# Edge counts of a graph kernel: carried rows instead of prefix differences, one gather per chunk, out degrees on GpSimd

## The chip, the cores and the metric

The kernel runs on one core of a Trainium2 chip. The time is that of the device, in microseconds, from the first to the last instruction of one execution. Five engines work side by side, each through its own queue in order: TensorE (PE; its weight loads are PEld), VectorE (DVE), ScalarE (ACT), GpSimd (POOL) and SyncE (SP). They wait for one another by semaphores only. Transfers are issued from SP's, ACT's and POOL's queues; gathers by index from POOL's.

## What is computed

3125 nodes with 64 features, 100000 edges sorted by destination, and four graph layers one after the other, each with a residual and a layer norm. The second layer has four attention convolutions, and attention over parallel edges between the same two nodes is what the edge counts serve:

```python
logits = jnp.sum(q[dst] * k[src], axis=-1) / sqrt(d)
m = segment_max(logits, dst); e = exp(logits - m[dst])
a = e / segment_sum(e, dst)[dst]
agg = segment_sum(a[:, None] * v[src], dst)
```

The kernel computes this densely: with n the number of edges from a source s to a destination d, the weight of the pair is exp(q.k + log n), and log 0 is a very negative number. So it needs the 3125 x 3125 table of counts (`logs` after the logarithm), once, in conv 0; conv 1 to 3 and the attention of the last layer read it back. The third layer also needs each node's out degree, the sum of the counts over all destinations, plus one.

## The kernel before

The phases run one after another, with a barrier between: setup, message phase (first layer's edge network), node phase, conv 0 to 3, the third layer (sheaf), the attention layer. Three of them have to do with the counts.

**Setup.** The 782 tiles of 128 edges and the windows of 5 destinations (`ND5`) are merged into 1408 steps (`IT`): in each step one tile of edges meets one window, so a tile that crosses a window's end stands in two steps. `it_tile` holds the tile of each step. For each node, `ends` counts by comparison how many tiles start at or before its window (L323, 25 instructions for each of two bounds), from which `upto` and `upto_before` are made: the rows of the table `prefix` that stand at the end of the node's window and at the end of the window before it.

**Message phase.** 50 blocks of 512 edges per quarter, 44 of which (`CB`) also count. The loop of a block is written out by hand on each engine. GpSimd gathers 16 times 128 source rows (L498). VectorE makes one-hot tiles for 8 steps at a time (`one_hots`, L532), TensorE multiplies them into PSUM tiles `pc` of four steps each (`counts`, L628): a row per (destination in the window, high part of the source), 125 rows, and 128 columns for the low part. Two steps are summed in pairs there. `evict` (L549) adds each pair to the running total of the step before, 256 columns at once, into `sums`, from where SP stores 32 steps a block to `prefix`. So `prefix` is a running total over all steps. An eviction waits for the one before it (semaphore `evicted`). Beside it run the edge network's own steps: `along` spreads destination rows (L557, L560), `add` (L567) waits for the gathered rows, and `scans` (L571, L573) wait for ScalarE's third layer. At the end the last running total, folded over the window, gives `out_deg` (L605 to L607, L671).

**Conv 0.** Per chunk of 128 destinations, 25 chunks: GpSimd gathers two rows per node from `prefix`, 12.5 KB each, into `logs` (three buffers) and `before` (two), in `pool_counts`. VectorE subtracts (`vector_counts`, L972), ScalarE takes the logarithm (L978, in two halves), VectorE turns log 0 into the large negative number (`vector_logs`, L984, two halves), SP stores the chunk for the later layers, and VectorE adds it to the scores and takes the maximum (`vector_peak`, L1065). ScalarE's exponential (L1035), TensorE's transposes (L991) and products (L1009) follow, as in conv 1 to 3; VectorE copies every second group of transposes (L1079) and the sums (L1083). In body c the subtraction is that of chunk c + 4, the logarithm that of c + 3 and the maximum that of c + 2.

## Time and profile before

| what | us |
|---|---|
| median of 3 runs (4452.4 to 4463.3) | 4458.3 |
| span of the profiled execution | 4452.2 |
| setup | 0 to 209 |
| message phase, of it counted blocks | 209 to 1277, 229.4 to 1172 |
| node phase | 1277 to 1384 |
| conv 0 | 1384 to 1860 |
| conv 1, 2 and 3 | 1860 to some 2840, 327 each |
| sheaf and attention layers | to 4452 |
| busy: PE 64%, DVE 68%, ACT 29%, POOL 41% | of the span |

The profiled execution is as long as the fastest run. A busy share is a mean over phases that are bound by different engines, so it is read by stretch; the phases' ends are where the engines' first instructions behind each barrier stand. The long rows of the profile are printed below, in the section before the prediction.

### The profile page before, as it was taken

The numbers are of one execution on the slowest core, as the hardware profiler recorded it, in microseconds if no ns is written. First come the engines' busy times: TensorE is split into PE (matmuls) and PEld (weight loads), VectorE is DVE, ScalarE is ACT, GpSimd is POOL, SyncE is SP. The second block draws the span as 40 slices with busy tenths as digits, with TensorE's granted clock in tenths as the row PEclk, the third lists the DMA queues.
The fourth block names the chain that finished last, engine by engine and source line by source line (L and its number), as shares of the span: only waits on it lengthen the run. The fifth ranks groups of instructions, "written<-read, shape, count | busy, mean of one in ns | idle before, by whom it ended". The sixth has DMA issues, their size and how long they took to land. (4 is left out here: it accounts for less than half of the span.)

```text
span 4452.2 us, 59437 instructions
## 1 busy us (share of the span) xinstructions
PE 2841.3 (64%) x19382; PEld 2063.4 (46%) x19382; DVE 3033.7 (68%) x4651; ACT 1270.5 (29%) x1892; POOL 1819.4 (41%) x1799
## 2 busy tenths in 40 slices
PE   1055555555525577699699699516666776771676
PEld 1033333333313344466466466315656665661455
DVE  9477777777532788556466466536777787784796
ACT  0011111111111577345345255101111111110684
POOL 4577777777740122000000000067777777742000
PEclk9977777777656798899899899657777777885798
DMA  5066676666611788334144144034655656541341
GB/s 185 23 154 164 166 178 172 169 164 175 146 38 75 293 328 331 118 144 158 60 153 163 46 158 158 1 74 86 124 115 108 121 115 122 107 88 27 137 166 65
DMA packets 736961, 598.41 MB, mean 134 GB/s; under 512 B 485479, under 2 KB 675748, under 8 KB 713324
## 3 DMA queue, kind: packets, MB, share of 16 engines
q1 hardware_dynamic: 462650, 389.91, 30.9%
q0 software_dynamic: 62880, 140.49, 11.1%
q10 hardware_dynamic: 211282, 66.03, 6.2%
q8 instruction: 92, 1.51, 0.1%
q14 instruction: 57, 0.47, 0.0%
HBM read 395.62 MB, written 200.61 MB: 134 GB/s over the span
## 5 line engine op out<-in xcount | busy, mean ns | idle before, releaser
L498 POOL DMA_INDIRECT ms_got_s<-table_src,ms_st_src x782 | 797.7, 1020 | 246.9 <-issue 237.7
L1582 POOL DMA_INDIRECT sh_got_s<-sheaf_src,sh_st_src x782 | 771.2, 986 | 243.3 <-issue 238.0
L1065 DVE CUSTOM_DVE_ANT_0 c_xs<-c_pa,c_logs 128x1024 f32<-128x1024 f32 (+1 forms) x400 | 379.2, 968 | 190.3 <-PE c_pa L1172 111.5
L126 POOL DMA_INDIRECT spread<-dst_tab,first_idx x25 | 24.2, 970 | 1129.7 <-DVEq L100 1122.3
L1009 PE MATMUL c_pa<-c_esT,c_v 128*64 128x128 f32 (+1 forms) x5000 | 398.8, 286 | 87.7 <-DVE c_esT L1079 59.8
L1764 PE MATMUL sh_pin<-ident,sh_term 128*128 128x128 f32 x3200 | 412.8, 296 | 22.2 <-DVEq L1680 22.2
L1764 PEld LDWEIGHTS sh_pin<-ident,sh_term 128*128 128x128 f32 x3200 | 410.6, 213 | 23.3 <-DVEq L1680 23.3
L1009 PEld LDWEIGHTS c_pa<-c_esT,c_v 128*64 128x64 f32 (+1 forms) x5000 | 277.2, 138 | 225.8 <-issue 119.3
L1172 PE MATMUL c_pa<-c_kT,c_q_st 64*128 64x512 f32 (+1 forms) x800 | 343.0, 550 | 43.3 <-DVE c_peaks L1065 27.7
L991 PE MATMUL c_pa<-ident,c_xs 128*128 128x128 f32 x2500 | 367.7, 285 | 0.0
L1035 ACT ACTIVATE c_xs<-c_xs,c_neg 128x1536 f32<-128x1536 f32 x200 | 317.8, 1589 | 57.2 <-DVE c_neg L1074 57.0
L628 PE MATMUL ms_pc<-ms_hot_l,ms_hot_x 128*125 128x256 bf16 (+1 forms) x1408 | 204.6, 305 | 200.2 <-DVE ms_hot_l L532 200.1
L1175 PE MATMUL c_pa<-c_kT,c_q_st 64*128 64x512 f32 x600 | 325.3, 652 | 0.0
L628 PEld LDWEIGHTS ms_pc<-ms_hot_l,ms_hot_x 128*125 128x125 bf16 x1408 | 167.9, 176 | 327.3 <-issue 326.9
L549 DVE TENSOR_TENSOR ms_sums<-ms_pc,ms_sums 125x256 f32<-125x256 f32 x704 | 297.9, 423 | 27.7 <-DVE ms_run_max L573 9.6
L1029 ACT ACTIVATE c_esT<-c_pa 128x512 f32<-128x512 f32 (+1 forms) x400 | 203.7, 513 | 370.3 <-PE c_pa L991 369.7
L991 PEld LDWEIGHTS c_pa<-ident,c_xs 128*128 128x128 f32 x2500 | 274.5, 142 | 70.7 <-issue 70.5
L1079 DVE COPY c_esT<-c_pa 128x512 f32<-128x512 f32 x300 | 206.8, 689 | 135.9 <-PE c_pa L991 135.7
L1780 PE MATMUL sh_pout<-ident,sh_run 128*128 128x128 f32 x400 | 85.6, 353 | 241.8 <-ACT sh_out_t L1843 241.8
L1675 DVE TENSOR_TENSOR sh_term<-sh_got_s,sh_pin 128x2048 f32<-128x2048 f32 x104 | 230.9, 2282 | 0.9
L1172 PEld LDWEIGHTS c_pa<-c_kT,c_q_st 64*128 64x128 f32 x800 | 138.7, 193 | 184.4 <-issue 134.0
L1695 DVE TENSOR_TENSOR_SCAN sh_run<-sh_cont,sh_run,sh_pin 128x512 f32<-128x512 f32 x100 | 128.0, 1280 | 106.5 <-PE sh_pin L1764 102.8
(368 smaller groups left out, 5118.4 us busy)
## 6 DMA issues: line engine op xcount, KB each, us to landing
c_logs<-logs SPq DMA_DIRECT2D x75, 1562.5 KB, 6.5
prefix<-ms_sums SPq DMA_DIRECT2D x44, 1792.0 KB
logs<-c_logs SPq DMA_DIRECT2D x25, 1562.5 KB, 7.1
at_logs<-logs SPq DMA_DIRECT2D x25, 1562.5 KB
runs<-ms_out_t ACTq DMA_DIRECT2D x200, 128.0 KB
sh_cont<-cont SPq DMA_DIRECT2D x100, 256.0 KB
sums<-sh_out_t ACTq DMA_DIRECT2D x100, 256.0 KB
ms_seq<-in_dst_seq SPq DMA_DIRECT2D x200, 64.1 KB
```

Of the source, the lines that this page charges most:

```text
L498: pool.indirect_dma_start(got_s[u][:, i, q, :], None, dram["table_src"], bass.IndirectOffsetOnAxis(st_src[u][:, i, q:q + 1].bitcast(U32), ...
L549: dve.tensor_tensor(sums[u][:, at:at + 2, :], pc[j % 4][0:ND5 * HI, 2 * g:2 * g + 2, :], base.to_broadcast([ND5 * HI, 2, LOW]), ALU.add).t ...
L628: ins = pe.matmul(pc[j % 4][0:ND5 * HI, i:end, :], hot_x[k % 2][:, 4 * h + i, 0:ND5 * HI], hot_l[k % 2][:, 4 * h + i, :].rearrange("p (o n ...
L991: ins = pe.transpose(self.pa[0:m, 4 + g % 3, P * j:P * j + P], self.xs[i % self.ring][:, P * k:P * k + m], ident)
L1009: ins = pe.matmul(self.pa[lo:lo + F, 7, 0:P], self.v[0:m, k, :], self.esT[0:m, k, :], start=(k < 2), stop=(k >= NC - 2), tile_position=(0, ...
L1035: act.activation(part, part, ACT.Exp, bias=self.neg[i % self.unroll][:, 0:1], accum_out=self.parts[:, ds(c * 2 + h, 1)]).then_inc(self.exp ...
L1065: dve.tensor_tensor_reduce(xs[:, lo:lo + m], scores(b, lo, m), logs[:, lo:lo + m], 1.0, -3e38, ALU.add, ALU.max, self.peaks[:, b:b + 1]).t ...
L1172: ins = pe.matmul(pa[:, 2 * (b % 2), 0:min(m, SW)], q[0:F, :], kT[0:F, lo:lo + min(m, SW)], start=True, stop=True, tile_position=(0, 0))
L1175: ins = pe.matmul(pa[:, 2 * (b % 2) + 1, 0:m - SW], q[F:P, :], kT[F:P, lo + SW:lo + m], start=True, stop=True, tile_position=(F, 0))
L1582: pool.indirect_dma_start(got_s[r][:, 4 * i + k, :], None, dram["sheaf_src"], bass.IndirectOffsetOnAxis(st_src[u][:, i, k:k + 1].bitcast(U ...
L1675: s.mark(dve.tensor_tensor(terms[k][:, :, :].rearrange("p t (a h) -> p t a h", a=4), got_s[r][:, :, 2 * H16 + H16 * b:2 * H16 + H16 * (b + ...
L1764: ins = pe.matmul(pin[j % 2][:, P * (i % 4):P * (i % 4) + P], term[:, 4 * i + 2 * k:4 * i + 2 * k + 2, :].rearrange("p t f -> p (t f)"), k ...
```

## The change

Three things change.

First, the counts are reset where a new window begins. The two steps of a pair are no longer added on TensorE, and each of the 1408 steps has an eviction of its own, of 128 columns: the row of the step before, times `carry`, plus the step's counts. `carry` is one where the step's tile is the tile after that of the step before (the window goes on) and zero where it is the same tile (a new window begins); setup makes it from `it_tile` with eleven small matmuls, a copy and a subtraction. A row of `prefix` is then the count of its own window.

Second, conv 0 therefore gathers one row per node, `upto`. The subtraction, the `before` buffers, `upto_before`, the 25 comparisons for it and the zero row of `prefix` go. `logs` has four buffers in conv 0 instead of three.

Third, the out degrees: GpSimd adds every chunk of counts to `total` (128x3125), 25 times; at the end of conv 0 TensorE sums `total` over its partitions (25 matmuls against a column of ones), and VectorE adds one, ahead of the mean.

```diff
@@ setup
+            pe.wait_ge(copied, 1)
+            tiles = pp[:, :, :].rearrange("p b n -> p (b n)")
+            for g in range(IG):
+                ins = pe.matmul(tiles[0:ND5 * HI, P * g:P * g + P], it_tile[:, g:g + 1].to_broadcast([P, ND5 * HI]),
+                                keep["ident"][:, :], start=True, stop=True)
+            ins.then_inc(stepped, 1)
...
-            for k, op in enumerate((ALU.is_le, ALU.is_lt)):
-                for c in range(NC):
-                    s.do(dve.tensor_scalar(hits[:, 0:T2 - 1], head_win[:, 1:T2], node_win[:, c:c + 1], None, op, ALU.add,
-                                           accum_out=ends[:, k, c:c + 1]))
+            for c in range(NC):
+                s.do(dve.tensor_scalar(hits[:, 0:T2 - 1], head_win[:, 1:T2], node_win[:, c:c + 1], None, ALU.is_le, ALU.add,
+                                       accum_out=ends[:, c:c + 1]))
...
+            dve.wait_ge(stepped, 1)
+            tiles = pp[0:ND5 * HI, :, :].rearrange("p b n -> p (b n)")
+            s.do(dve.tensor_copy(keep["carry"][:, 1:IT], tiles[:, 0:IT - 1]))
+            s.mark(dve.tensor_tensor(keep["carry"][:, 1:IT], tiles[:, 1:IT], keep["carry"][:, 1:IT], ALU.subtract))
             dve.wait_ge(got_rows, 16 * 2 * NC)
@@ message phase, evict
-                    for g in range(2):
-                        at = 4 * j + 2 * g
-                        dve.wait_ge(evicted, 2 * (PB * b + j) + g + 8)
-                        base = sums[u][:, at - 1:at, :] if at else sums[1 - u][:, 4 * PB - 1:4 * PB, :]
-                        dve.tensor_tensor(sums[u][:, at:at + 2, :], pc[j % 4][0:ND5 * HI, 2 * g:2 * g + 2, :],
-                                          base.to_broadcast([ND5 * HI, 2, LOW]), ALU.add).then_inc(evicted, 1)
+                    for g in range(4):
+                        at = 4 * j + g
+                        dve.wait_ge(evicted, 4 * (PB * b + j) + g + 16)
+                        before = sums[u][:, at - 1, :] if at else sums[1 - u][:, 4 * PB - 1, :]
+                        dve.scalar_tensor_tensor(sums[u][:, at, :], before, keep["carry"][:, ds(b * 4 * PB + at, 1)],
+                                                 pc[j % 4][0:ND5 * HI, g, :], ALU.mult, ALU.add).then_inc(evicted, 1)
...
-                        end = 2 * (i // 2) + 2
-                        ins = pe.matmul(pc[j % 4][0:ND5 * HI, i:end, :], hot_x[k % 2][:, 4 * h + i, 0:ND5 * HI],
-                                        hot_l[k % 2][:, 4 * h + i, :].rearrange("p (o n) -> p o n", o=1)
-                                        .to_broadcast([P, end - i, LOW]), start=(i % 2 == 0), stop=(i % 2 == 1))
+                        ins = pe.matmul(pc[j % 4][0:ND5 * HI, i, :], hot_x[k % 2][:, 4 * h + i, 0:ND5 * HI],
+                                        hot_l[k % 2][:, 4 * h + i, :], start=True, stop=True)
@@ conv 0
+        def gather(c):
+            if c >= n:
+                pool.wait_ge(self.peaked, (c - n + 1) * NS)
+                pool.wait_ge(self.stored[c % n], 16 * (c // n))
+            pool.indirect_dma_start(self.logs[c % n][:, :], None, self.prefix_d,
+                                    bass.IndirectOffsetOnAxis(upto[:, c:c + 1].bitcast(U32), 0)).then_inc(self.upto_in[c % n], 16)
+
+        def add(c):
+            pool.wait_ge(self.upto_in[c % n], 16 * (c // n + 1))
+            pool.wait_ge(self.counted, c)
+            pool.tensor_tensor(self.total[:, 0:N], self.total[:, 0:N], self.logs[c % n][:, 0:N], ALU.add).then_inc(self.counted, 1)
+
+        for c in range(n):
+            gather(c)
+        pool.wait_ge(self.cleared, 1)
+        for c in range(n):
+            add(c)
+        gather(n)
+        for c in range(n, NC):
+            if c + 1 < NC:
+                gather(c + 1)
+            add(c)
+
+    def tensor_counts(self, pe):
+        pe.wait_ge(self.counted, NC)
         for c in range(NC):
-            gather(c)
-
-    def vector_counts(self, dve, c):
-        dve.wait_ge(self.upto_in[c % self.buffers], 16 * (c // self.buffers + 1))
-        dve.wait_ge(self.before_in[c % 2], 16 * (c // 2 + 1))
-        logs = self.logs[c % self.buffers]
-        dve.tensor_tensor(logs[:, 0:N], logs[:, 0:N], self.before[c % 2][:, 0:N], ALU.subtract).then_inc(self.counted, 1)
+            ins = pe.matmul(self.pa[:, 7, P + c:P + c + 1], self.total[:, P * c:P * c + P], self.ones[:, :], start=True, stop=True)
+        ins.then_inc(self.added_up, 1)
...
                 sm.vector_out(dve, c, i)
-                if l == 0 and sm.has(c + 4):
-                    sm.vector_counts(dve, c + 4)
...
+            if l == 0:
+                dve.wait_ge(sm.added_up, 1)
+                s.mark(dve.tensor_scalar(keep["out_deg"][:, :], pa[:, 7, P:P + NC], 1.0, None, ALU.add))
             sm.vector_mean(dve, s, agg)
```

On VectorE, half of an eviction call in the message phase before: `pc` are the counts in PSUM, `sums` the rows; the register and ISA rows set addresses and the values that are waited for.

```order
L541 ISA
L544 REGISTER_ALU
L547 ISA
L549 TENSOR_TENSOR ms_sums0<-ms_pc0,ms_sums1 125x256
L547 REGISTER_ALU
L549 TENSOR_TENSOR ms_sums0<-ms_pc0,ms_sums0 125x256
```

And the same place after the change:

```order
L546 ISA
L549 REGISTER_ALU
L552 ISA
L554 ISA
L554 SCALAR_TENSOR_TENSOR ms_sums0<-ms_sums1,carry,ms_pc0 125x128
L552 REGISTER_ALU
L554 ISA
L554 SCALAR_TENSOR_TENSOR ms_sums0<-ms_sums0,carry,ms_pc0 125x128
L552 REGISTER_ALU
L554 ISA
L554 SCALAR_TENSOR_TENSOR ms_sums0<-ms_sums0,carry,ms_pc0 125x128
```

Two operations have become four (three are shown), each with one more row for the address of its `carry` column.

On VectorE, the end of a body of conv 0 and the start of the next, before:

```order
L1071 TENSOR_REDUCE c0_neg2<-c0_peaks 128x1
L1074 TENSOR_SCALAR c0_neg2<-c0_neg2 128x1
L984 SCALAR_TENSOR_TENSOR c0_logs0<-c0_logs0 128x1589
L1083 COPY c0_sums<-c0_pa 128x128
L972 TENSOR_TENSOR c0_logs1<-c0_logs1,c0_before0 128x3125
L1079 COPY c0_esT<-c0_pa 128x512
```

And after:

```order
L1076 TENSOR_REDUCE c0_neg2<-c0_peaks 128x1
L1079 TENSOR_SCALAR c0_neg2<-c0_neg2 128x1
L989 SCALAR_TENSOR_TENSOR c0_logs3<-c0_logs3 128x1589
L1088 COPY c0_sums<-c0_pa 128x128
L1084 COPY c0_esT<-c0_pa 128x512
```

The subtraction is gone, and nothing has moved into its place.

On GpSimd, the start of conv 0 before:

```order
L958 DMA c0_logs0<-prefix,upto 128x3200
L962 DMA c0_before0<-prefix,upto_before 128x3200
L958 DMA c0_logs1<-prefix,upto 128x3200
L962 DMA c0_before1<-prefix,upto_before 128x3200
L958 DMA c0_logs2<-prefix,upto 128x3200
L962 DMA c0_before0<-prefix,upto_before 128x3200
```

And after:

```order
L954 DMA c0_logs3<-prefix,upto 128x3200
L960 TENSOR_TENSOR c0_total<-c0_total,c0_logs0 128x3125
L960 TENSOR_TENSOR c0_total<-c0_total,c0_logs1 128x3125
L960 TENSOR_TENSOR c0_total<-c0_total,c0_logs2 128x3125
L960 TENSOR_TENSOR c0_total<-c0_total,c0_logs3 128x3125
L954 DMA c0_logs0<-prefix,upto 128x3200
L954 DMA c0_logs1<-prefix,upto 128x3200
L960 TENSOR_TENSOR c0_total<-c0_total,c0_logs0 128x3125
L954 DMA c0_logs2<-prefix,upto 128x3200
```

The second gather is gone; from then on a gather and an addition alternate, the addition of a chunk behind the gather of the next one.

## Rows read from the trace of the kernel before

**Rows 1.** Stretches: length, busy us of PE, PEld, DVE, ACT, POOL, clock, DMA.
```profile
229.40:1172.00 942.60, 546.36 (x2555) 362.65 (x2556) 729.32 (x1320) 164.34 (x262) 727.01 (x708) 0.76 0.67 167
1488.00:1813.00 325.00, 245.82 (x1941) 160.07 (x1942) 278.24 (x372) 234.70 (x283) 67.01 (x40) 0.92 0.81 311
```

**Rows 2.** Groups of GpSimd, 229.4 to 1172: busy, mean ns; idle before, releasers.
```profile
L498 POOL DMA_INDIRECT ms_got_s<-table_src,ms_st_src x708 | 727.4, 1027 | 215.8 <-issue 214.0 <-PE ms_p L650 1.8
```

**Rows 3.** Groups of VectorE, 229.4 to 1172.
```profile
L549 DVE TENSOR_TENSOR ms_sums<-ms_pc,ms_sums 125x256 f32<-125x256 f32 x704 | 297.9, 423 | 27.7 <-DVE ms_run_max L573 9.6
...
L571 DVE TENSOR_TENSOR_SCAN ms_run_sum<-ms_cont,ms_run_sum,ms_p 128x512 f32<-128x512 f32 x44 | 56.3, 1280 | 58.7 <-ACT ms_p L692 58.7
L560 DVE TENSOR_TENSOR_SCAN ms_of_dst<-ms_cont,ms_of_dst,ms_pd 128x512 f32<-128x512 f32 x44 | 56.3, 1280 | 88.7 <-PE ms_pd L617 88.7
...
L567 DVE TENSOR_TENSOR ms_hin<-ms_p,ms_of_dst 128x512 f32<-128x512 f32 x44 | 30.4, 691 | 22.8 <-PE ms_p L650 22.8
```

**Rows 4.** Groups of VectorE in conv 0, 1513 to 1813.
```profile
L972 DVE TENSOR_TENSOR c_logs<-c_logs,c_before 128x3125 f32<-128x3125 f32 x20 | 68.3, 3413 | 7.0 <-DMA c_before<-prefix,upto_before 7.0
L1079 DVE COPY c_esT<-c_pa 128x512 f32<-128x512 f32 x60 | 41.2, 687 | 8.9 <-PE c_pa L991 8.9
...
L1083 DVE COPY c_sums<-c_pa 128x128 f32<-128x128 f32 x19 | 5.3, 281 | 0.0
```

**Rows 5.** Group of ScalarE in conv 0, 1513 to 1813.
```profile
L978 ACT ACTIVATE c_logs<-c_logs,c_tiny 128x1536 f32<-128x1536 f32 (+1 forms) x40 | 61.8, 1592 | 64.8 <-DVE c_logs L972 64.8
```

**Rows 6.** Groups of VectorE over the whole span; L323 and L1919 take a per-partition scalar.
```profile
L323 DVE TENSOR_SCALAR_CACHE_REDUCE su_hits<-su_head_win,su_node_win 128x781 f32<-128x781 f32 x50 | 51.4, 1028 | 1.8
...
L1293 DVE TENSOR_SCALAR h<-c_xs 128x1600 f32<-128x1600 f32 x4 | 4.0, 994 | 0.1
...
L1919 DVE TENSOR_SCALAR sn_part<-x,sn_coeff 128x400 f32<-128x400 f32 x4 | 1.4, 422 | 0.0
```

**Rows 7.** Timeline of VectorE in setup: start, length, idle before and releaser.
```profile
147.00 3.49 DVE L333 TENSOR_TENSOR su_below<-su_rows,nid 128x3200 f32<-128x3200 int32 x1 [4.14 <-DMA su_rows<-in_dst_tiles,su_bound_idx]
```

**Rows 8.** Timeline of VectorE, an eviction call and what follows it.
```profile
308.81 1.79 DVE L549 TENSOR_TENSOR ms_sums<-ms_pc,ms_sums 125x256 f32<-125x256 f32 x4
310.52 0.67 DVE L532 TENSOR_TENSOR ms_hot_x<-ms_iota,cell 128x1008 bf16<-128x1008 bf16 x1
```

**Rows 9.** Timeline of VectorE, the first block that does not count.
```profile
1182.39 0.69 DVE L567 TENSOR_TENSOR ms_hin<-ms_p,ms_of_dst 128x512 f32<-128x512 f32 x1 [8.27 <-PE ms_p L650]
```

**Rows 10.** Timeline of VectorE in conv 0, ahead of the bodies and in the first.
```profile
1454.83 3.42 DVE L972 TENSOR_TENSOR c_logs<-c_logs,c_before 128x3125 f32<-128x3125 f32 x1 [7.03 <-DMA c_before<-prefix,upto_before]
...
1481.12 3.42 DVE L972 TENSOR_TENSOR c_logs<-c_logs,c_before 128x3125 f32<-128x3125 f32 x1 [4.17 <-DMA c_before<-prefix,upto_before]
...
1492.54 1.75 DVE L984 SCALAR_TENSOR_TENSOR c_logs<-c_logs 128x1536 f32<-128x1536 f32 x1
...
1496.51 1.82 DVE L984 SCALAR_TENSOR_TENSOR c_logs<-c_logs 128x1589 f32<-128x1589 f32 x1
```

**Rows 11.** Groups of GpSimd over the whole span.
```profile
L225 POOL IOTA su_tile_no<- 128x782 int32 x1 | 0.8, 770 | 0.0
...
L222 POOL TENSOR_SCALAR_AFFINE_SELECT ident<-ident 128x128 f32<-128x128 f32 x1 | 0.3, 282 | 0.3 <-POOL ident L219 0.3
```

**Rows 12.** Timelines of GpSimd and VectorE in conv 0.
```profile
1496.48 0.94 POOL L958 DMA_INDIRECT c_logs<-prefix,upto  x1 [17.45 <-DVE c_peaks L1065]
1497.72 1.42 POOL L962 DMA_INDIRECT c_before<-prefix,upto_before  x1 [0.30 <-issue]
...
1513.45 3.42 DVE L972 TENSOR_TENSOR c_logs<-c_logs,c_before 128x3125 f32<-128x3125 f32 x1 [0.99 <-DMA c_before<-prefix,upto_before]
...
1514.39 3.28 POOL L962 DMA_INDIRECT c_before<-prefix,upto_before  x1 [0.30 <-issue]
```

**Rows 13.** Timeline of TensorE at the end of conv 0.
```profile
1836.05 5.79 PE L1017 MATMUL c_pa<-c_fold,c_sums 128*128 128x64 f32 x50 [0.38 <-DVE c_sums L1083]
```

More of the change, by code:

```diff
@@ L668, in _ @@
             loop(pe, body)
-            pe.wait_ge(dv, 3)
-            pe.wait_ge(act1, NB)
-            pe.matmul(p1[:, 0:HI], sums[1][:, 4 * PB - 1, :], fold[:, :], start=True, stop=True).then_inc(folded, 1)
         @block.scalar
@@ L876, in __init__ @@
         self.l, self.ring, self.buffers, self.unroll, self.ahead, self.counts = l, ring, buffers, unroll, ahead, counts
[L877 removed]
+        assert unroll % ring == 0 and (counts or unroll % buffers == 0) and unroll <= 4
         self.logs_d = dram["logs"].rearrange("(c p) s -> c p s", p=P)
@@ L892, in __init__ @@
             self.tiny = ph.sb("tiny", [P, 1])
-            self.before = [ph.sb(f"before{u}", [P, NP]) for u in range(2)]
+            self.total, self.ones = ph.sb("total", [P, NP]), ph.sb("ones", [P, 1])
             self.prefix_d = dram["prefix"]
+            self.cleared, self.added_up = ph.sem("cleared"), ph.sem("added_up")
             self.counted, self.logged, self.evened = (ph.sem(n) for n in ("counted", "logged", "evened"))
             self.upto_in = [ph.sem(f"upto_in{k}") for k in range(buffers)]
-            self.before_in = [ph.sem(f"before_in{u}") for u in range(2)]
             self.stored = [ph.sem(f"stored{k}") for k in range(buffers)]
@@ L1106, in conv_phase @@
         gain, offset = ph.sb("gain", [P, F]), ph.sb("offset", [P, F])
-        sm = Softmax(nc, ph, dram, l, ring=3, buffers=3, unroll=3, ahead=2, counts=(l == 0))
+        sm = Softmax(nc, ph, dram, l, ring=3, buffers=3 if l else 4, unroll=3, ahead=2, counts=(l == 0))
         mid, square, agg = (t[:, 0:NC * F].rearrange("p (c f) -> p c f", f=F) for t in sm.xs)
@@ L1233, in _ @@
             if l == 0:
-                for c in range(3):
-                    sm.vector_counts(dve, c)
                 for c in range(2):
```

60 lines of the change are left out of this document (23 added, 37 removed).

## The prediction

> **What bounds the kernel now.** I read the table of stretches first, then what each engine waits for in the two stretches that the change touches, then single blocks in order of time. The change works in setup, in the message phase and in conv 0; the rest, 2185 to 4452 us among it, keeps its instructions and is taken as unchanged.
>
> The 44 counted blocks of the message phase take 942.6 us, 21.42 us each [rows 1]. GpSimd gathers there almost without a pause: 727.4 us busy, and of its 215.8 us between gathers 214.0 are its own issue [rows 2]. So GpSimd sets the pace, but narrowly. VectorE waits for gathered rows (the sum in `p1`, L567) only 22.8 us in 44 blocks, 0.52 us a block; its other waits are for TensorE's transposes (L560, 88.7 us) and for ScalarE's last layer (L571, 58.7 us), both inside its own chain [rows 3]. There is 0.5 us of slack a block.
>
> In conv 0 the 300 us from 1513 to 1813 hold 20 chunks (L972 stands there 20 times [rows 4]), 15.0 us each. VectorE is busy 278.2 of the 325 us around them, 12.8 us a chunk, 3.41 of them the subtraction L972; ScalarE is busy 234.7 us, 10.8 a chunk, and idles 64.8 us, 3.2 a chunk, for that subtraction [rows 1, 4, 5]. Conv 0 is bound by VectorE with the subtraction in its chain.
>
> **Setup: nothing.** 25 of the 50 counting instructions of L323 go, at 1.03 us [rows 6], and so do two small ones; a copy and a subtraction of 125x1407 come in, some 1.5 us each at the rate of the other 1x operations. But VectorE already waits 4.1 us for the gathered `su_rows` before it goes on at 147.0 us [rows 7]; it will reach that wait some 24 us earlier and go on when it did. The eleven small matmuls and the zero-row DMA that goes are off that path. If the cover were gone it would be a gain, never a loss.
>
> **Message phase: a loss of 115 us.** An eviction call (8 steps) is now four chained operations of 256 columns: 1.71 us from the first to the next instruction, 424 ns each and some 30 ns from the end of one to the start of the next [rows 3, 8]. It becomes eight of 128 columns, each multiplying the row before by a per-partition scalar, each waiting for the one before it. Half the columns do not halve the price. The copies of 512 and 128 columns out of PSUM take 687 and 281 ns, 1.05 ns a column [rows 4]; so 128 columns less leave 424 - 134 = 290 ns, and eight with their gaps come to 8 x 290 + 7 x 30, less the 80 ns by which the next instruction starts early, 2.45 us: 0.74 us more a call. That is the lower bound. The upper one has the price of a per-partition scalar: L1919, with one, takes 422 ns for 400 columns, where L1293 without one takes 994 for 1600; at the slope of L1293 (0.53 ns a column above the 150 ns that the PSUM copies have beside their columns) L1919 would take 361, so the scalar costs some 60 ns; L323, also with one, has 1028 - 781 x 1.05 = 208 ns of fixed time against 150 [rows 4, 6]. With 58 ns a piece the call is 2.91 us, 1.20 more. I take the upper bound, because two rows of different operations agree on it. The address of the scalar costs two register instructions per operation; I count nothing, since they fit behind the operation before, as those of the present calls do, and up to 0.1 us each if they don't.
>
> Four calls a block: + 4.8 us. What waits give back: the gather wait, 0.5; of the wait for ScalarE (mean 1.33 us [rows 3]) 1.1, since the third call stands right ahead of it; of the 2.0 us for the transposes 0.4, as the eight counting matmuls ahead of them shrink from 384 to 256 columns a pair. That leaves + 2.8 us: VectorE's block is 24.2 us, above GpSimd's 21.4, and VectorE sets the pace. 44 x 2.8 = 123 us. In exchange GpSimd is ahead when counting stops, and the first block after, where VectorE now waits 8.27 us for rows [rows 9], gets them in time: - 8. Queued behind the longer calls are the next one-hots and with them TensorE's counts, and `staged`, for which GpSimd now waits. The final fold (L605 to L607) lies beside ScalarE's last stores: nothing. Sum: + 115 us; with the lower bound 0.74, + 3.0 - 0.5 - 0.9 - 0.4 = 1.2 a block, + 53 - 8 = + 45 us.
>
> **Conv 0: a gain of 60 us.** Its start: ahead of the first body VectorE subtracts four chunks, and waits 7.03 us and 4.17 us for their second gathers [rows 10]: 4 x 3.4 + 11.2 = 24.8 us. All this goes, since GpSimd adds and ScalarE takes logarithms while TensorE still makes q, k and v; I count 24.
>
> The steady chunk: without L972 VectorE is busy 9.4 us a chunk, ScalarE 10.8 [rows 1, 4]. ScalarE also has a few short waits for transposes, so I take 11.5 us as the pace if nothing else stood in the way. But GpSimd now adds 128x3125 from two SBUF tiles. Nothing like it is in the trace: the iota of 782 columns takes 770 ns, the affine select of 128 takes 282 [rows 11], so 3.1 to 6.9 us; I take 6.9, since the add reads and writes, as the select does. And GpSimd and VectorE are not independent: where VectorE runs an operation with two SBUF inputs, GpSimd's work stops. The gather at 1514.39 takes 3.28 us, where one at 1496.48 takes 0.94, and ends 0.8 us after the subtraction of 1513.45 + 3.42; the one at 1497.72 ends 0.8 after the L984 of 1496.51 + 1.82 [rows 10, 12]. The add and L984 (two per chunk, both inputs in SBUF) then exclude each other. The order shows how they meet: the peak of a chunk releases the gather and then the add, VectorE's second L984 runs first the add gets in behind it (the gather between them alone takes 0.94), and the first L984 of the next body, some 4 us later, waits until the add ends. The cycle is: second L984 1.8, add 6.9, hand-over 0.2, first L984 to second L984 4.0 (1492.54 to 1496.51 [rows 10], no wait in it): 12.9 us, above ScalarE's 11.5. 21 full chunks x (15.0 - 12.9) = 44 us; the first chunk already loses 2 of the 24 to the add.
>
> That VectorE is held by GpSimd, and not only GpSimd by VectorE, no row shows. The Trainium skill has it as a rule, page "SBUF — State Buffer", section "SBUF: two separate sides": whichever of the two starts first holds the shared port pair for its whole instruction. The Trainium skill, page "GPSIMD Engine Reference", section 3.1, gives 4.497 us for an fp32 add of 2048 columns on GpSimd, by which an estimate for 3125 is 6.9 us and the sum stays as it is.
>
> The end: 25 matmuls over `c_total` and the out degrees stand ahead of the mean. The 50 passes of the fold take 5.79 us [rows 13]; as much again, with VectorE's three small steps no longer beside it: + 6. Sum: - 22 - 44 + 6 = - 60 us. The halved gather traffic is worth nothing of its own: VectorE waits for it only 7.0 us in 20 chunks [rows 4].
>
> **The sum.** + 115 - 60 = + 55. The profiled span is 4452.2 us, the median 4458.3; I add to the median, as the fastest run (4452.4) is the span: 4513 us, said as 4512.
>
> **Rivals.** (A) The scalar is free and the evictions cost 0.74 a call: + 45 - 60 = - 15, 4443 us, faster. For it: no row has this very operation with a scalar; against it, the two rows above. It decides below some 0.85 us a call, where the message phase costs what conv 0 gives. (B) GpSimd's add does not hold VectorE (or lasts 3.1 us and is out before the next L984): the pace is ScalarE's 11.5, 21 x 3.5 = 74 instead of 44, and all 24 at the start: conv 0 - 92, the sum + 23, 4481 us. (A and B) + 45 - 92 = - 47, 4411 us. (C) The evictions are hidden behind GpSimd's gathers, the message phase stays: - 60, 4398 us; against it stand the 0.52 us of slack. (D) The add takes 9 us or more: the cycle is 15.0, conv 0 gives 16, the sum is + 99, 4557 us.
>
> **Chances.** Forecast 0.33, A 0.22, B 0.17, A and B 0.15, D 0.07, C 0.06. The range 4405 to 4540 holds the first three and over half of A and B, 0.81. A measurement can tell 0.2%, 9 us, from no change. Slower: 0.32 + 0.14 (B) + 0.07 (D) + 0.02 (A) = 0.55; faster: 0.14 (A) + 0.15 + 0.06 = 0.35; same: the rest, 0.10.
>
> **What would show it.** The new operation at 0.35 us, counted blocks at 24.2 us with VectorE waiting for no gather and GpSimd waiting for `staged`; at 0.29 us and 22.6, A holds. In conv 0: the add at 6.9 us, the first L984 of a body starting when it ends, ScalarE no longer waiting for `c_logs`, 12.9 us a chunk; at 11.5, B holds. Setup ending where it did. A message block that stays at 21.4 would make the whole prediction wrong.

## The result and the profile after

The changed kernel takes 4665.1 us (median; 4659.6 to 4667.7), the kernel before, measured alongside, 4460.6 (4452.4 to 4463.3). The ratio is 1.0459, 95% interval 1.0444 to 1.0473: slower by 205 us, where 55 had been forecast, and outside the range (4405 to 4540). The profiled execution has a span of 4663.7 us, that of before 4452.2.

The table of stretches shows where the time went. Its columns are the stretch, its length, the busy time and number of instructions of PE, PEld, DVE, ACT and POOL, the granted clock, the DMA share and GB/s; the first row is the 44 counted blocks of the message phase, the second 20 steady chunks of conv 0, both of the kernel after.

```profile
229.20:1436.60 1207.40, 595.84 (x2558) 358.17 (x2559) 918.29 (x2024) 166.32 (x264) 702.13 (x710) 0.59 0.56 131
...
1738.00:1990.00 252.00, 209.19 (x1729) 137.58 (x1727) 228.37 (x311) 213.80 (x256) 166.99 (x38) 0.96 0.70 251
```

The counted blocks have grown from 942.6 us [rows 1] to 1207.4, from 21.4 to 27.4 us each: 265 us lost in this stretch alone. The rest of the message phase and the node phase, up to conv 0's copy of v, is 7.7 us shorter. In conv 0, 60.6 us from that copy to the first `sums` copy have become 43.6; from the third to the 23rd `sums` copy a chunk takes 12.65 us instead of 14.63 (all paces of conv 0 below are taken so); from the last one to the first of conv 1 it is 98.8 us instead of 91.3. Conv 0 has gained 55 us. What follows has the same instructions as before and takes 2534.7 us in this profile, 2525.2 in that of before; in the other runs below it lies between 2528 and 2539, so these 9 us are scatter, not an effect.

The groups of instructions in the counted blocks, kernel after, VectorE and then GpSimd: busy time, mean ns of one, idle time ahead of them and what ended it.

```profile
L554 DVE SCALAR_TENSOR_TENSOR ms_sums<-ms_sums,carry,ms_pc 125x128 f32<-125x128 f32 x1408 | 487.5, 346 | 197.8 <-DVE ms_sums L554 55.6 <-DVE ms_run_max L578 14.6
...
L565 DVE TENSOR_TENSOR_SCAN ms_of_dst<-ms_cont,ms_of_dst,ms_pd 128x512 f32<-128x512 f32 x44 | 56.3, 1279 | 69.7 <-PE ms_pd L618 69.7
L576 DVE TENSOR_TENSOR_SCAN ms_run_sum<-ms_cont,ms_run_sum,ms_p 128x512 f32<-128x512 f32 x44 | 56.3, 1279 | 3.3
...
L572 DVE TENSOR_TENSOR ms_hin<-ms_p,ms_of_dst 128x512 f32<-128x512 f32 x44 | 29.8, 678 | 0.0
...
L503 POOL DMA_INDIRECT ms_got_s<-table_src,ms_st_src x710 | 702.6, 990 | 499.9 <-issue 499.9
```

Against [rows 2, 3]: an eviction takes 346 ns, as forecast (348). But the idle time ahead of the evictions is 197.8 us where it was 27.7. The other waits of VectorE have shrunk as forecast, that for ScalarE (L576, before L571) from 58.7 to 3.3, that for gathered rows (L572, before L567) to nothing. GpSimd, whose gathers stood close together, now has 499.9 us between them: it waits for VectorE. The profile puts this down to `issue`, but in each of 42 blocks the first gather stands for 5.7 to 7.3 us and starts 0.74 us after VectorE's copy of the block's indices (L531) has ended. TensorE's granted clock is lower in these blocks than before (0.59 for 0.76), but that isn't what lengthens them: VectorE's wait for the transposes is shorter than before (69.7 us for 88.7).

One call of eight evictions in order of time, kernel after, to set beside [rows 8]:

```profile
812.18 0.34 DVE L554 SCALAR_TENSOR_TENSOR ms_sums<-ms_sums,carry,ms_pc 125x128 f32<-125x128 f32 x1
812.68 0.35 DVE L554 SCALAR_TENSOR_TENSOR ms_sums<-ms_sums,carry,ms_pc 125x128 f32<-125x128 f32 x1 [0.15 <-DVE ms_sums L554]
813.18 2.80 DVE L554 SCALAR_TENSOR_TENSOR ms_sums<-ms_sums,carry,ms_pc 125x128 f32<-125x128 f32 x6 [0.15 <-DVE ms_sums L554]
815.90 0.72 DVE L537 TENSOR_TENSOR ms_hot_x<-ms_iota,cell 128x1008 bf16<-128x1008 bf16 x1
```

From one eviction to the next it is 0.50 us: 0.35 of work and 0.15 of gap, where the evictions of before have a gap of 0.034 us in the trace. The call takes 3.72 us, not 2.91.

What stands in the gap is seen in the view of one line, here L554 of the kernel after (durations min/median/max, first and last start; DVEq is VectorE's sequencer):

```profile
L554 DVEq FUSED_REGOPS  x1408: 46/57/71, 235.0 to 1436.3; - x176
L554 DVE SCALAR_TENSOR_TENSOR ms_sums<-ms_sums,carry,ms_pc x1408: 329/347/350, 235.7 to 1436.4; 125x128 f32<-125x128 f32 x176
```

One register instruction per eviction, 57 ns, on the line of the eviction: it forms the address of the `carry` column. The built program's order, with the semaphores that each row waits for, tells why it does not run while the eviction before it does. First the kernel before, then after (`ms_evicted` is the semaphore `evicted` of the code):

```
L547 REGISTER_ALU
L549 TENSOR_TENSOR ms_sums<-ms_pc,ms_sums 125x256 [waits ms_evicted]
```

```
L552 REGISTER_ALU
L554 ISA [waits ms_evicted]
L554 SCALAR_TENSOR_TENSOR ms_sums<-ms_sums,carry,ms_pc 125x128
```

The wait for the previous eviction stands on the first instruction behind it in the code. That was the eviction itself; now it is the address. In the sequencer's records of such a call an address instruction begins 38 ns after the eviction before it has ended, and the next eviction about 0.11 us after that. Whether this is the cause was tested first.

In conv 0, two groups over the whole kernel after, and a piece of its timeline:

```profile
L989 DVE SCALAR_TENSOR_TENSOR c_logs<-c_logs 128x1536 f32<-128x1536 f32 (+1 forms) x50 | 142.3, 2852 | 0.0
```

```profile
L960 POOL TENSOR_TENSOR c_total<-c_total,c_logs 128x3125 f32<-128x3125 f32 x25 | 179.4, 7175 | 1.9 <-DMA c_logs<-prefix,upto 1.0
```

```profile
1853.75 6.85 POOL L960 TENSOR_TENSOR c_total<-c_total,c_logs 128x3125 f32<-128x3125 f32 x1
...
1856.24 1.22 DVE L1070 CUSTOM_DVE_ANT_0 c_xs<-c_pa,c_logs 128x1024 f32<-128x1024 f32 x1
...
1857.38 4.85 DVE L989 SCALAR_TENSOR_TENSOR c_logs<-c_logs 128x1536 f32<-128x1536 f32 x1
...
1862.15 0.68 DVE L1084 COPY c_esT<-c_pa 128x512 f32<-128x512 f32 x1
```

VectorE's L989, with two inputs in SBUF, takes 4.85 us where its kind took 1.8 [rows 10, L984]. GpSimd's addition ends at 1853.75 + 6.85 = 1860.60; L989 ends 1.63 us later, at 1862.23. It does its work after the addition is over. L1070, which reads PSUM and SBUF, runs beside the same addition at its usual 1.2 us. So VectorE is held, not only GpSimd, and the hold shows as a longer operation and not as idle time (0.0 in the group).

The addition stands behind a gather, and GpSimd waits ahead of the gathers. The group of the gathers in 20 steady chunks:

```profile
L954 POOL DMA_INDIRECT c_logs<-prefix,upto x18 | 22.9, 1273 | 77.3 <-DMA logs<-c_logs 43.4 <-DVE c_peaks L1070 33.9
```

In every second chunk the maximum (`c_peaks`) releases the gather, in the others the end of a store (`logs<-c_logs`), as at 1853.75 above; there the prediction had the maximum alone.

### The profile page after: what moved, and what is told of

The parts are those of the page before. It is cut to its first block and busy times, and to the rows that moved or that the text cites. A ratio compares the mean times of both kernels' runs of the same rounds, so it can differ in the third digit from the quotient of the medians.

```text
span 4663.7 us, 62316 instructions
## 1 busy us (share of the span) xinstructions
PE 2902.9 (62%) x19452; PEld 2077.2 (45%) x19452; DVE 3168.3 (68%) x5281; ACT 1270.4 (27%) x1892; POOL 1930.4 (41%) x1799
## 5 line engine op out<-in xcount | busy, mean ns | idle before, releaser
L503 POOL DMA_INDIRECT ms_got_s<-table_src,ms_st_src x782 | 771.1, 986 | 535.3 <-issue 527.5
L554 DVE SCALAR_TENSOR_TENSOR ms_sums<-ms_sums,carry,ms_pc 125x128 f32<-125x128 f32 x1408 | 487.5, 346 | 197.8 <-DVE ms_sums L554 55.6
L1070 DVE CUSTOM_DVE_ANT_0 c_xs<-c_pa,c_logs 128x1024 f32<-128x1024 f32 (+1 forms) x400 | 378.8, 967 | 167.9 <-PE c_pa L1177 85.1
L628 PE MATMUL ms_pc<-ms_hot_l,ms_hot_x 128*125 128x128 bf16 x1408 | 174.0, 294 | 452.1 <-DVE ms_hot_l L537 452.1
L628 PEld LDWEIGHTS ms_pc<-ms_hot_l,ms_hot_x 128*125 128x125 bf16 x1408 | 144.2, 200 | 614.8 <-issue 614.8
L1787 PE MATMUL sh_pout<-ident,sh_run 128*128 128x128 f32 x400 | 86.3, 356 | 230.4 <-ACT sh_out_t L1850 229.4
```

What stands on the lines that cost most here:

```text
L503: pool.indirect_dma_start(got_s[u][:, i, q, :], None, dram["table_src"], bass.IndirectOffsetOnAxis(st_src[u][:, i, q:q + 1].bitcast(U32), ...
L554: dve.scalar_tensor_tensor(sums[u][:, at, :], before, keep["carry"][:, ds(b * 4 * PB + at, 1)], pc[j % 4][0:ND5 * HI, g, :], ALU.mult, ALU ...
L628: ins = pe.matmul(pc[j % 4][0:ND5 * HI, i, :], hot_x[k % 2][:, 4 * h + i, 0:ND5 * HI], hot_l[k % 2][:, 4 * h + i, :], start=True, stop=True)
L1070: dve.tensor_tensor_reduce(xs[:, lo:lo + m], scores(b, lo, m), logs[:, lo:lo + m], 1.0, -3e38, ALU.add, ALU.max, self.peaks[:, b:b + 1]).t ...
```

## The experiments

### The address or the chain

The edits move lines: L984 of the kernel before is L989 in the kernel after and in e4, L987 in e5, L990 in e10 and e12, L992 in e7 and e11.

Two theories stood for the gap of 0.15 us. e1 copies the 32 `carry` columns of a block once into a small tile, so that the scalar's address is fixed:

```diff
+            def carries(b, u):
+                dve.tensor_copy(carried[u][:, :], keep["carry"][:, ds(b * 4 * PB, 4 * PB)]).then_inc(carry_in, 1)
...
-                        dve.scalar_tensor_tensor(sums[u][:, at, :], before, keep["carry"][:, ds(b * 4 * PB + at, 1)],
+                        dve.scalar_tensor_tensor(sums[u][:, at, :], before, carried[u][:, at:at + 1],
```

> The changed kernel, but the 32 carry columns of a block are copied once a block into a small tile, so that each eviction's scalar stands at a fixed address. Theory 1: in the changed kernel an eviction waits 0.15 us behind the one before it because the wait stands on the register instruction that forms the scalar's address, which therefore cannot run behind the previous operation. Then the gap falls from 145-151 ns to the 34 ns of the kernel before, a call of 8 takes 3.0 us for 4.0, a counted block 24.1 us for 27.4, and the whole some 145 us less than the changed kernel's 4665: about 4520. Theory 2: the gap is what it takes to pass the row just written, or the scalar, from one chained operation to the next; then the gap stays at 0.15 us, the block at 27.4, the time at 4665.

It took 4547.1 us, ratio to the kernel before 1.0196 (1.0176 to 1.0215): 118 us less than the changed kernel. A call in its timeline, then its groups in the counted blocks:

```profile
805.76 3.02 DVE L559 SCALAR_TENSOR_TENSOR ms_sums<-ms_sums,ms_carried,ms_pc 125x128 f32<-125x128 f32 x8
808.70 0.68 DVE L538 TENSOR_TENSOR ms_hot_x<-ms_iota,cell 128x1008 bf16<-128x1008 bf16 x1
```

```profile
L559 DVE SCALAR_TENSOR_TENSOR ms_sums<-ms_sums,ms_carried,ms_pc 125x128 f32<-125x128 f32 x1408 | 488.8, 347 | 53.2 <-DVE ms_run_max L583 9.6
...
L581 DVE TENSOR_TENSOR_SCAN ms_run_sum<-ms_cont,ms_run_sum,ms_p 128x512 f32<-128x512 f32 x44 | 56.3, 1279 | 25.7 <-ACT ms_p L694 25.7
```

All gaps between evictions of a call are now 34 to 36 ns but one, a call takes 2.94 us, a block 24.8. The operation itself is as long as before (347 ns), and the register instruction for the wait's value is still there. So the address instruction behind the wait is the cause, and the chain of rows is not (theory 2 would have left 0.15). How the 0.11 us divide between the instruction itself (57 ns) and what follows it is not shown: no run forms the address ahead of the wait. The block fell by 2.7 us and not by 3.3: the wait for ScalarE came back with 0.5 us a block (25.7 us for 3.3), and the copy costs 0.2.

e2 takes the scalar and its address away altogether; every eviction multiplies by 1.0, so the reset of the counts is left out:

```diff
-                        dve.scalar_tensor_tensor(sums[u][:, at, :], before, keep["carry"][:, ds(b * 4 * PB + at, 1)],
+                        dve.scalar_tensor_tensor(sums[u][:, at, :], before, 1.0,
```

> The changed kernel, but every eviction multiplies by the constant 1.0, so the counts are not reset; no scalar is read and no address formed. Theory 1 with the price of the scalar as forecast (58 ns of 348): operations of 290 ns, gaps of 34 ns, call 2.5 us, block 22.1 to 22.5 us, about 4440. Rival: the 346 ns belong to an operation with a multiply and an add on two tensors, scalar or not: operations stay at 346, the block comes to 24.0, the time to 4515, as with the fixed address. Theory 2 (the gap belongs to the chain of rows, not to the scalar): gap 0.15 us, block 25.6 or more, 4585.

It took 4488.0 us, ratio 1.0070 (1.0050 to 1.0091). Its groups in the counted blocks:

```profile
L554 DVE SCALAR_TENSOR_TENSOR ms_sums<-ms_sums,ms_pc 125x128 f32<-125x128 f32 x1408 | 402.9, 286 | 52.2 <-DVE ms_run_max L578 9.6
...
L576 DVE TENSOR_TENSOR_SCAN ms_run_sum<-ms_cont,ms_run_sum,ms_p 128x512 f32<-128x512 f32 x44 | 56.3, 1280 | 50.0 <-ACT ms_p L688 49.9
```

The operation is 286 ns, so the per-partition scalar costs 347 - 286 = 61 ns: the prediction's 58 and its 290 for the operation without one were right. A call is 2.45 us, the lower bound of the prediction to the digit. But the block is 23.4 us, not 22.1 to 22.5: of the wait for ScalarE 50.0 us stay, as against 58.7 in [rows 3], so only the waits for gathers and transposes are given back. Even with a free scalar, then, the changed kernel is slower.

### Conv 0 alone

e3 puts the paired evictions of the kernel before ahead of the changed conv 0 (the diff is that of the message phase, reversed).

> Conv 0 of the changed kernel behind the paired evictions of the kernel before; the counts are running totals that are not reset. Theory: the parts add up, so the blocks are at 21.4 us and conv 0 is worth what the trace of after shows, 55 us: 4405 (before 4460). Rival: part of conv 0's gain is borrowed from the message phase (rows stored earlier or later, other work at the phase's end): then the time lies off 4405 by more than 10 us.

It took 4404.4 us, ratio 0.9875 (0.9857 to 0.9893): 51 us less than the kernel before, with blocks of 21.4 us and a chunk of 12.66. The parts add up. What the change gains in conv 0 is real, and the message phase loses five times as much.

### The hold

e4 lets GpSimd add 64 columns only:

```diff
-            pool.tensor_tensor(self.total[:, 0:N], self.total[:, 0:N], self.logs[c % n][:, 0:N], ALU.add).then_inc(self.counted, 1)
+            pool.tensor_tensor(self.total[:, 0:64], self.total[:, 0:64], self.logs[c % n][:, 0:64], ALU.add).then_inc(self.counted, 1)
```

> The changed kernel, but GpSimd adds only the first 64 columns of each chunk of counts, so the out degrees are left out but for 64. Theory: GpSimd's 7.2 us add holds VectorE's operation with two inputs in SBUF (L989, 2.85 us in the mean for 1.78) and so sets conv 0's pace. With the short add L989 is back at 1.78 and the chunk falls from 12.8 us to 11.5, ScalarE's own sum: 21 x 1.3 = 27 us less, and some 4 at the start: about 4635. Rival: the pace comes from the store and gather that pass a buffer on: 12.8 us stays, 4660.

It took 4622.3 us, ratio 1.0363 (1.0338 to 1.0387), 43 us less than the changed kernel. The view of its line L989:

```profile
L989 DVE SCALAR_TENSOR_TENSOR c_logs<-c_logs x50: 1749/1783/1928, 1700.0 to 1967.7; 128x1536 f32<-128x1536 f32 x25, 128x1589 f32<-128x1589 f32 x25
```

No L989 is above 1.93 us (8.4 at most in the kernel after), and a chunk takes 11.15 us. The store and the gather did not keep the pace at 12.65; the long addition did.

e7 cuts the addition into three pieces of 1042 columns, to let VectorE in between.

```diff
+            for lo in range(0, N, 1042):
+                hi = min(lo + 1042, N)
+                ins = pool.tensor_tensor(self.total[:, lo:hi], self.total[:, lo:hi], self.logs[c % n][:, lo:hi], ALU.add)
+            ins.then_inc(self.counted, 1)
```

> The changed kernel with GpSimd's add cut into three pieces of 1042 columns. If the hold lasts one instruction, VectorE's L989 waits for at most one piece (2.4 us): its mean falls from 2.85 to 2.2 us or less, the chunk from 12.65 to some 11.8, the time by 17 us to 4648. Rival: the pieces follow each other so closely that VectorE does not get in between: L989 at 2.85, chunk 12.65, 4668.

It took 4658.6 us, ratio 1.0441 (1.0424 to 1.0459), which overlaps with the changed kernel's interval; the chunk is 12.48 us and L989 (here L992) 2.59 in the mean. From its timeline:

```profile
1858.25 4.76 POOL L962 TENSOR_TENSOR c_total<-c_total,c_logs 128x1042 f32<-128x1042 f32 x2
1859.74 4.89 DVE L992 SCALAR_TENSOR_TENSOR c_logs<-c_logs 128x1536 f32<-128x1536 f32 x1
```

VectorE asks at 1859.74, in the first of two pieces that end at 1863.01, and ends at 1864.63, 1.62 us behind them: it did not get in between. At another place it did:

```profile
1969.87 8.70 POOL L962 TENSOR_TENSOR c_total<-c_total,c_logs 128x1042 f32<-128x1042 f32 x3 [3.20 <-DMA c_logs<-prefix,upto]
...
1970.47 3.46 DVE L992 SCALAR_TENSOR_TENSOR c_logs<-c_logs 128x1589 f32<-128x1589 f32 x1
```

Here L992 ends at 1973.93 and the three pieces at 1978.57; they take 8.70 us where three that VectorE leaves alone take 7.1. Of the 16 operations that ask while a first or second piece runs, 7 got in ahead of the next piece and 9 waited for all that were left; what decides between them is open. So each reading held in part, and the gain, if there is one, is too small for the medians to tell.

e8 has both edits, the fixed address and the three pieces.

> The changed kernel with both edits: the carry columns copied once a block to a fixed address, and GpSimd's add in three pieces. The two touch different phases, so they add: 4547 - 17 = 4530, still slower than the kernel before, since eight evictions of 347 ns a call stay for four of 424.

4543.6 us, ratio 1.0175 (1.0155 to 1.0196), which overlaps with that of e1 (1.0176 to 1.0215): the fixed address does nearly all of it, the 17 us for the pieces are not to be seen, and the changed kernel so mended is still slower than the one before.

### The gain without the loss

e3 showed that conv 0's gain does not need the reset. e5 is the kernel before, with the subtraction moved from VectorE to GpSimd and a fourth buffer of logs; two gathers per chunk stay. Cut to its core:

```diff
+        def subtract(c):
+            pool.wait_ge(self.upto_in[c % self.buffers], 16 * (c // self.buffers + 1))
+            pool.wait_ge(self.before_in[c % 2], 16 * (c // 2 + 1))
+            pool.tensor_tensor(logs[:, 0:N], logs[:, 0:N], self.before[c % 2][:, 0:N], ALU.subtract).then_inc(self.counted, 1)
+        gather(0)
+        for c in range(NC):
+            if c + 1 < NC:
+                gather(c + 1)
+            subtract(c)
```

> The kernel before (paired evictions, running totals, two gathers per chunk), with the subtraction moved from VectorE to GpSimd and four buffers of logs for three. Theory: conv 0's gain comes from taking the subtraction off VectorE, not from the reset of the counts; what limits the chunk then is the mutual hold, as in the changed kernel (12.65 us for 14.6): 20 x 2 = 40 us less in the steady part, some 15 at the start, nothing lost at the end: about 4405, with the message phase at 21.4 us a block. Rival: the second gather now counts, since it moves 4.8 MB a chunk; the kernel before moved 315 GB/s at a share of 0.82 of its transfer engines, so 12.5 us is the least, and with the wait of each subtraction for both gathers the chunk stays at 14 us or more: 4440 or above.

It took 4425.3 us, ratio 0.9919 (0.9901 to 0.9936): faster than both, but the chunk is 14.17 us. Most of the gain is conv 0's start (60.6 us to the first `sums` copy have become 41.0). From its timeline:

```profile
1561.24 0.95 POOL L958 DMA_INDIRECT c_logs<-prefix,upto  x1 [6.82 <-DMA logs<-c_logs]
...
1563.45 6.82 POOL L969 TENSOR_TENSOR c_logs<-c_logs,c_before 128x3125 f32<-128x3125 f32 x1
...
1564.48 7.42 DVE L987 SCALAR_TENSOR_TENSOR c_logs<-c_logs 128x1536 f32<-128x1536 f32 x1
...
1575.37 0.60 ACT L1032 ACTIVATE c_esT<-c_pa 128x512 f32<-128x512 f32 x1 [6.14 <-PE c_pa L994]
```

The end of a store releases the gather, and the subtraction behind it starts 1 us ahead of VectorE's operation, which then stands 5.6 us; ScalarE idles 6.14 us behind that. e6 cuts the subtraction in two halves, one after the other.

> The same, with GpSimd's subtraction cut in two halves, those of ScalarE's logarithm. If the hold is for one whole instruction, VectorE waits for half as long at most: L984 at some 2.3 us in the mean for 2.85, the chunk at 12.2 us, about 4395. If the transfers set the chunk, nothing moves against the whole subtraction.

4427.5 us, ratio 0.9919 (0.9902 to 0.9937), chunk 14.16: no difference. That spoke for the transfers, and as it turned out wrongly. e10 keeps it whole, but lets it wait until the second L984 of a body is done; GpSimd's order is otherwise that of e5.

> The whole subtraction on GpSimd, waiting for the second L984 of a body only. It takes 6.9 us where 4.5 are free, so the first L984 is held for about 2.4 us each time (4.2 us for that one, 3.0 in the mean), and the chunk comes to about 13 us: 4403. Rival as for the placed halves: 14.1 us and 4426.

4420.5 us, ratio 0.9916 (0.9902 to 0.9930), chunk 13.97: near the rival, though L984 takes 3.05 us in the mean, as forecast. In every second chunk the store releases the gather so late that the L984 waited for is over by then, and the subtraction starts ahead of the next one as in e5 (1591.34 and 1592.62 in the trace; that L984 takes 7.15 us). e9 places each half: half 0 waits for the second L984 of a body, half 1 for the first of the next.

```diff
+            if c >= 4:
+                pool.wait_ge(self.evened, 2 * (c - 1) + h)
```

> The halved subtraction on GpSimd again (kernel before, two gathers), but each half now waits for the VectorE operation that it must not meet: half 0 until the second L984 of a body is done, half 1 until the first of the next body is. Theory: what cost e5 and e6 their gain is that the gather's release put the subtraction right ahead of VectorE's L984, which then stood 5.6 us; placed behind them, two halves of 3.5 us fit the 4.5 and some 3 us between these operations, L984 falls from 3.14 us in the mean to 2.0 or less, and the chunk from 14.16 to some 12.6 us, near the 12.3 us that the transfers need (share 0.87 at 14.17): 20 x 1.5 = 30 us less, 4397. Rival: transfers set the chunk already: 14.1 us stays, 4426.

4495.8 us, ratio 1.0081 (1.0067 to 1.0095), chunk 17.96: a miss. In its timeline ScalarE waits for the subtraction, and the view of the tile `before` tells how long a gather took to land:

```profile
1599.08 1.62 ACT L987 ACTIVATE c_logs<-c_logs,c_tiny 128x1589 f32<-128x1589 f32 x1 [5.74 <-POOL c_logs L972]
```

```profile
DMA to landing us min/median/max: 9.6/12.7/15.6
```

The gathers had been put between the halves of the chunk before, and landed too late for the subtraction that they feed. e11 issues them ahead of both of these halves. That is GpSimd's order in e6, so that e11 is e6 with the two placing waits and nothing else.

> As the placed halves, but the gathers of a chunk are issued one chunk earlier, behind the second half of the subtraction. In the placed halves a gather took 12.7 us from issue to landing (median) and was issued too late, so ScalarE waited for the subtraction (102 us in all). Theory: with that wait gone the hold theory's forecast stands: L984 at 2.0 us or less, chunk 12.6 us, 4397. Rival: GpSimd, which now waits for a store, both gathers and VectorE in turn, stays the late one: 14 us or more, 4420 or above.

4382.9 us, ratio 0.9832 (0.9813 to 0.9851), chunk 12.42: 75 us faster than the kernel before. With the same transfers as in e6 the chunk is 1.7 us shorter, so the transfers did not set it there. The chunk is that of the theory (12.6), but its reason is not: L984 (here L992) still takes 3.02 us in the mean, not 2.0. From its timeline:

```profile
1603.60 3.47 POOL L972 TENSOR_TENSOR c_logs<-c_logs,c_before 128x1536 f32<-128x1536 f32 x1
...
1605.39 3.30 DVE L992 SCALAR_TENSOR_TENSOR c_logs<-c_logs 128x1536 f32<-128x1536 f32 x1
...
1608.78 3.57 POOL L972 TENSOR_TENSOR c_logs<-c_logs,c_before 128x1589 f32<-128x1589 f32 x1 [1.71 <-DVE c_logs L992]
...
1610.87 3.15 DVE L992 SCALAR_TENSOR_TENSOR c_logs<-c_logs 128x1589 f32<-128x1589 f32 x1
```

Half 0 starts late, behind its gathers, and both operations of VectorE are held, by some 1.5 us each. From 1500 to 1740 us GpSimd waits for L992 18 times, 30.6 us in all, each time ahead of half 1; the wait of half 0 was already met. e12 takes only the two placing waits out again. What is left is e6, instruction for instruction, so its rival of the early gathers had been measured before it ran.

> As the gathers one chunk ahead (4383), but without the two waits that hold each half of the subtraction back until an L984 is done. In that run the chunk was 12.4 us as forecast, but L984 still took 3.02 us in the mean, so it is open which edit gave the gain. If the early gathers gave it, the time stays at 4383 and the chunk at 12.4. If the placement gave it, the chunk goes back to 14.1 us, as in the halves without either (4427), some 4420.

4421.0 us, ratio 0.9912 (0.9895 to 0.9929), chunk 14.19, as e6 (4427.5, 14.16): the two waits give the gain of e11, some 38 us. They give it in this order of the gathers only; in e9 they lost. From its timeline:

```profile
1569.45 6.94 POOL L970 TENSOR_TENSOR c_logs<-c_logs,c_before 128x1536 f32<-128x1536 f32 x2
...
1569.61 8.40 DVE L990 SCALAR_TENSOR_TENSOR c_logs<-c_logs 128x1536 f32<-128x1536 f32 x1
```

Without the wait between them, both halves pass while VectorE stands: 1569.45 + 6.94 + 1.6 is where it ends. In e6 and in e12 all ten operations that ask during half 0 wait for both halves, which is why cutting alone changed nothing. The copies that ScalarE makes of its groups of transposes, 1500 to 1740 us, first of e11, then of e12:

```profile
L1037 ACT ACTIVATE c_esT<-c_pa 128x512 f32<-128x512 f32 (+1 forms) x77 | 36.8, 503 | 34.8 <-PE c_pa L999 34.8
```

```profile
L1035 ACT ACTIVATE c_esT<-c_pa 128x512 f32<-128x512 f32 x67 | 31.9, 501 | 62.7 <-PE c_pa L997 62.7
```

L984 is held for about as long in e10, e11 and e12 (3.05, 3.02 and 3.23 us in the mean), but the chunk takes 13.97, 12.42 and 14.19 us. In e10 and e12 most of the hold falls on one operation of every second chunk (5.6 to 8.4 us long), in e11 it is spread over both operations of every chunk (most 3.0 to 3.9 us). ScalarE's wait for transposes is 34.8 us in e11 for 62.7 in e12, and VectorE's idle time ahead of its maxima and copies in the same stretch 8.9 us for 28.3. This suggests that a long hold stops TensorE and ScalarE behind VectorE, and that short ones are partly taken out of waits that VectorE had anyway, but no run has measured that by itself.

## Why the prediction was wrong

| step | forecast | measured |
|---|---|---|
| setup | 0 | 0 (first copy of the message phase at 215.5 and 215.2 us) |
| eviction, ns | 348 | 346 |
| gap between evictions, ns | 30 | 145 to 151 |
| call of eight, us | 2.91 | 3.72 |
| given back per block: gathers, ScalarE, transposes, us | 0.5, 1.1, 0.4 | 0.52, 1.26, 0.43 |
| counted block, us | 24.2 | 27.4 |
| message phase, us | + 115 | + 257 |
| chunk of conv 0 before, us | 15.0 | 14.63 |
| conv 0: start, chunk, end | - 22, 12.9, + 6 | - 17, 12.65, + 7.5 |
| conv 0, us | - 60 | - 55 |
| sum, us | + 55 | + 205 |

**The step that failed** is one sentence of the message phase: "The address of the scalar costs two register instructions per operation; I count nothing, since they fit behind the operation before, as those of the present calls do, and up to 0.1 us each if they don't." In the program it is one instruction for the address, beside one that makes the wait's value. The latter does fit; the address does not, because the wait for the previous eviction stands on it. Seven of the eight evictions of a call pay some 0.11 us for it: the call takes 3.72 us for 2.94 with a fixed address (e1), which is 137 us in 176 calls; 118 of them are seen in e1's time, since the wait for ScalarE and the copy take some back. With a call of 3.72 us and the prediction's own other terms the block is 21.42 + 4 x (3.72 - 1.71) - 2.0 = 27.46 us, which is what was measured (27.45). The bound, "up to 0.1 us each", was named, but it was not carried to the upper end of the range: read as 0.1 us per eviction, 1408 x 0.1 = 141 us on top of 4512 is 4653, within 12 us of the result. "As those of the present calls do" was taken from register instructions that carry no wait for the eviction before; the built program's order shows the wait on the address row before anything is run.

**The scalar and the operation** were right: 61 ns for 58, 286 for 290, from rows of other operations. Rival A (scalar free) would have come out slower too (4488 in e2, not 4443), since ScalarE's wait stays when the calls are short.

**What waits give back** came out in all three parts, but for ScalarE's part that was luck: 1.1 us a block had been reckoned for a call of 2.91 us, and the 1.26 belong to one of 3.72. With the forecast's call (2.94 in e1) it is 0.75, with that of rival A (2.45 in e2) it is 0.20 for 0.9. So this term was mis-sized as well, by some 15 us in 44 blocks: even without the address instruction the changed kernel is slower by some 90 us (e1, 8 of them for the copy), not by 55. The tail of 8 us was right: VectorE's wait of 8.27 us is 0.25. VectorE became the bound of the blocks and GpSimd waits for it, as forecast; rival C (evictions hidden behind the gathers) fell.

**Conv 0** was right in its mechanism, but for the store that releases every second gather, and nearly in its size. Its steady part came out (44 us, measured 45) from two chunks that were both too long: the 15.0 us of before are 14.63, since 300 us with 20 subtractions in them are 20.5 chunks, and the 12.9 of after are 12.65. The addition takes 7.18 us for 6.9, and VectorE's first operation of a body waits until it ends, as forecast from GpSimd being held in [rows 12]. The Trainium skill, page "SBUF — State Buffer", section "SBUF: two separate sides", has a VectorE operation with two SBUF inputs and a GpSimd operation that reads SBUF exclude each other at a shared port pair, whoever starts first for its whole instruction; the 4.85 us of L989, ending 1.63 us after the addition, agree, and e6 and e12 go further, with holds through two instructions. Rival B (no hold) would have been a pace of 11.5 us; e4 without the long addition gives 11.15, so its price was right and its condition wrong; rival D fell with an addition of 7.18 us. The start lost more to the addition than the 2 us counted (43.6 us to the first `sums` copy with it, 36.6 in e4). The end is longer by the passes over `total`, after the fold of [rows 13]; both on PE, kernel after:

```profile
2030.51 5.79 PE L1022 MATMUL c_pa<-c_fold,c_sums 128*128 128x64 f32 x50 [0.39 <-DVE c_sums L1088]
2036.14 7.80 PE L976 MATMUL c_pa<-c_ones,c_total 128*128 128x1 f32 x50
```

As many passes over as many weights take 7.80 us, not 5.79. The clock tells why; the stretches of the fold, of the first 3.2 us of the passes over `total`, and of the rest:

```profile
2030.50:2036.10 5.60, 5.59 (x50) 5.59 (x51) 0.00 (x0) 0.00 (x0) 0.00 (x0) 1.00 0.01 3
2036.20:2039.40 3.20, 3.20 (x31) 3.20 (x30) 0.00 (x0) 0.00 (x0) 0.00 (x0) 1.00 0.00 0
2039.40:2043.90 4.50, 4.50 (x22) 4.46 (x22) 0.00 (x0) 0.00 (x0) 0.00 (x0) 0.50 0.00 0
```

From 2030.51 us on the engine does these passes and nothing else; at 2039.40 the granted clock falls from 1.00 to 0.50, from 2.4 to 1.2 GHz, and a pass takes 213 ns instead of 111. The fold of the kernel before [rows 13] was over before its clock fell.

**The sum and the chances.** The sign was right, with a chance of 0.55. On the spans the error is 156 us (211 for 55): 142 in the message phase, 5 in conv 0, and the 9 us of scatter behind it; on the medians it is 150.

## What to carry to other kernels

In a chain of short operations, look at which instruction a wait stands on: a register instruction that forms an address behind the wait is paid each time (here 0.11 us), one that stands ahead of it cost nothing here. Take addresses that move with a loop out of the chain (here one copy per block), and price the bound of such a step in the range, times its count. Where GpSimd and VectorE hold each other, cutting GpSimd's work up pays little by itself (e6, e7); pieces with a wait for VectorE between them paid in e11, once their gathers were early enough, and lost in e9, where they weren't. Before a run is made to tell two edits apart, compare its order of instructions with that of the runs at hand: e12 was e6 again.

## What the runs showed of the hardware

- An address instruction of 57 ns behind a wait lengthens the step of a chain by some 0.11 us (gap 0.145 to 0.151 us for 0.035); its own time is half of that.
- A per-partition scalar costs 61 ns in an operation of 125x128 with one input in SBUF and one in PSUM (347 and 286 ns).
- Two halves of a subtraction on GpSimd that follow each other without a wait held VectorE through both in 20 of 20 cases (e6, e12; up to 8.40 us for an operation of 1.75). Between thirds of an addition it got in in 7 of 16 (e7). With a wait for VectorE ahead of the second half it got in each time (e11).
- An operation that is held is shown as busy, with no idle time ahead of it: 4.85 us at 0.0 us idle.
- The second of two gathers per chunk took 12.7 us from issue to landing (median, e9), the only gather of a chunk 10.3 in the kernel after; GpSimd's placing has to leave that much.
- At the end of conv 0 TensorE's granted clock fell from 1.00 to 0.50 during the passes over `total`, and a pass of one column then took 213 ns for 111.
